# Mixing products with 64 moving columns in place of 128, in an adaptive-layer kernel on eight cores

### What is the reference?

```python
def _L0_cond_ref(x, weights, condition):          # x (64, 32, 512), weights (16, 32, 32)
    W = weights[condition]
    return jnp.einsum('bct,bcd->bdt', x, W)

x = x + _L0_ffn_ref(_L0_cond_ref(x, L0_cond_weights, itok_B_0_15), ...)    # gate, up, silu, down
x = x + _L1_ffn_ref(_L1_cond_ref(x, L1_cond_log_dt, ...), L1_ffn_w, ...)   # convolution over 512, fp8 product
```

### What was edited?

`mix_w` has 64 columns for each group in place of 128. Each mixing product takes these 64 columns as its moving operand, and writes the first 64 of the group's 128 columns in PSUM. The memset of the zero half, its semaphore and the wait on it go. Everything that reads the product's result read only the 64 columns already.

```diff
-        mix_w = sb("mix_w", [P, G, P])
+        mix_w = sb("mix_w", [P, G, MIX_COLS])
...
-        s_bd0 = sem("mix_w_cleared")
...
-            nc.gpsimd.memset(mix_w[:, :, MIX_COLS:], 0.0).then_inc(s_bd0, 1)
...
-                dve.wait_ge(s_bd0, 1)
...
                     for k in range(KT):
-                        last = M(mix_banks[k][:, g * P:(g + 1) * P], x_in[:, g, k * P:(k + 1) * P], mix_w[:, g, :],
+                        last = M(mix_banks[k][:, g * P:g * P + MIX_COLS], x_in[:, g, k * P:(k + 1) * P], mix_w[:, g, :],
                                  start=True, stop=True)
```

### What does the profiler show before the change?

The page is one execution under the profiler, slowest core; times in us unless marked ns, Lnnn a source line. Parts: engine busy times, 40 slices in busy tenths (PEclk is TensorE's granted clock), DMA queues, the critical chain, the costliest instruction groups (busy, mean ns, idle before and its releaser), DMA issues.

```text
span 89.1 us, 2170 instructions; the slowest of 8 cores (86.9 to 89.1 us)
## 1 busy us (share of the span) xinstructions
PE 75.8 (85%) x853; PEld 72.4 (81%) x853; DVE 63.6 (71%) x177; ACT 31.5 (35%) x70; POOL 32.3 (36%) x62
## 2 busy tenths in 40 slices
PE   5991999999799998999999999897049979999820
PEld 5971999989699997999999999786039969999610
DVE  0598733889999999472399999558997697633670
ACT  0600053313034460495624123155928312326500
POOL 4299200184679545332054054918306000000000
PEclk9999569999999999999999999999855699999997
DMA  1979999999999999999980898999997100000024
GB/s 19 201 181 337 336 293 307 328 360 329 367 336 338 332 309 347 352 325 336 309 246 9 243 145 85 215 279 336 161 172 225 42 0 0 11 0 0 0 81 155
DMA packets 8986, 18.82 MB, mean 211 GB/s; under 512 B 1552, under 2 KB 6160, under 8 KB 8848
## 3 DMA queue, kind: packets, MB, share of 16 engines
q0 software_dynamic: 2160, 11.01, 38.9%
q1 hardware_dynamic: 6096, 6.71, 32.8%
q10 hardware_dynamic: 720, 0.97, 3.6%
HBM read 18.12 MB, written 0.57 MB: 210 GB/s over the span
## 4 chain that ended last, share of the span: by engine, by line
PE 48%; DVE 31%; DMA 8%; issue 5%; ACT 3%; SPq 1%; DVEq 0%; ACTq 0%
PE ps_gate L942 8%; PE acc L959 8%; DMA x_in<-x_mix 8%; PE ps_up L942 7%; PE ps_misc L1008 4%; PE ps_up L1008 4%; DVE x_in L582 4%; PE ps_gate L1023 3%; PE acc L1023 3%; PE acc L933 3%; DVE u L878 3%; DVE x_in L871 3%; PE ps_misc L933 2%; PE ps_misc L979 2%; PE acc L986 2%
## 5 line engine op out<-in xcount | busy, mean ns | idle before, releaser
L354 POOL TENSOR_TENSOR h_lo<-x_in,h_hi 128x256 fp32r<-128x256 f32 x13 | 11.7, 903 | 19.0 <-ACT h_hi L460 19.0
L959 PE MATMUL acc<-h_hi,ffn_weights 128*128 128x256 f32 x56 | 14.4, 290 | 0.6 <-DVE h_lo L808 0.4
L959 PE MATMUL acc<-h_lo,ffn_weights 128*128 128x256 f32 x56 | 14.0, 282 | 0.0
L460 ACT ACTIVATE h_hi<-x_in 128x256 fp32r<-128x256 f32 x14 | 5.8, 417 | 22.0 <-DVE x_in L582 22.0
L959 PEld LDWEIGHTS acc<-h_hi,ffn_weights 128*128 128x128 f32 x56 | 10.7, 191 | 1.2 <-issue 0.9
L582 DVE SCALAR_TENSOR_TENSOR x_in<-ps_up,param,x_in 128x256 f32<-128x256 f32 x14 | 6.7, 481 | 5.6 <-PE ps_up L942 3.0
L959 PEld LDWEIGHTS acc<-h_lo,ffn_weights 128*128 128x128 f32 x56 | 10.7, 191 | 0.0
L942 PE MATMUL ps_gate<-y_hi,ffn_weights 128*128 128x256 f32 x56 | 9.6, 290 | 0.0
L942 PE MATMUL ps_up<-y_hi,ffn_weights 128*128 128x256 f32 x56 | 9.0, 283 | 0.0
L942 PE MATMUL ps_gate<-y_lo,ffn_weights 128*128 128x256 f32 x56 | 9.0, 283 | 0.0
L942 PE MATMUL ps_up<-y_lo,ffn_weights 128*128 128x256 f32 x56 | 9.0, 283 | 0.0
(11 more groups left out here) (166 smaller groups left out, 143.4 us busy)
## 6 DMA issues: line engine op xcount, KB each, us to landing
ffn_weights<-weights POOLq DMA_DIRECT2D x13, 768.0 KB, 14.0
toep<-conv_kernel_padded SPq DMA_DIRECT2D x8, 512.0 KB, 12.3
w_raw<-w SPq DMA_DIRECT2D x1, 1024.0 KB, 11.1
x_in<-x_mix SPq DMA_DIRECT2D x2, 256.0 KB, 5.0
x_in<-x_mix ACTq DMA_DIRECT2D x2, 256.0 KB, 7.2
ffn_weights<-weights POOLq DMA_DIRECT2D x1, 512.0 KB, 6.8
x_residual<-x_rows SPq DMA_DIRECT2D x1, 512.0 KB, 8.8
ffn_weights<-weights POOLq DMA_DIRECT2D x1, 256.0 KB, 9.4
```

Of the source, the lines that this page charges most:

```text
L354: nc.gpsimd.tensor_tensor(h_lo[:, j % HBUFS, :], act_h[:, j % HBUFS, :], h_hi[:, j % HBUFS, :].bitcast(F32), ALU.subtract).then_inc(s_hlo, 1)
L460: A(h_hi[:, j % HBUFS, :], act_h[:, j % HBUFS, :], ACT.Copy).then_inc(s_hhi, 1)
L959: last = M(acc_chunk(c), down_w[:, j, c * P:(c + 1) * P], h[:, j % HBUFS, :], start=(j == 0 and part == 0 and first), stop=(j == NJ - 1 an ...
```

### How fast was the old version?

| what | value |
|---|---|
| time, median of 3 runs | 91.69 us (91.64 to 91.82) |
| the profiled execution's own time | 90.93 us |
| its span on the slowest core (core 6) | 89.1 us |
| spans of the eight cores | 86.9 to 89.1 us |
| mean granted TensorE clock, core 6 / the eight | 0.935 / 0.935 to 0.980 |
| TensorE matmul busy | 75.8 us (85%) |
| TensorE weight loads busy | 72.4 us (81%) |
| VectorE busy | 63.6 us (71%) |
| ScalarE, GpSimd busy | 31.5 us, 32.3 us |

### What was predicted before the run?

The prediction took TensorE's mixing stream, paced by its stationary loads, as the bound: a saving of about 0 gave 91.6 us. The range was 90.4 to 92.6 us; slower by over 0.2% had chance 0.31.

### Faster or slower?

The edit cost 2.1% of the run time.

The changed kernel takes 93.35 us (median of 6 runs, 92.83 to 93.63) where the kernel before took 91.75 us beside it; the ratio is 1.0212, with a 95% interval of 1.0169 to 1.0254. It is slower by 1.6 us. (Ratios here leave out runs in which one die of the chip was disturbed, so they are not exactly the ratio of two medians.) The profiled execution took 92.83 us, its span is 91.0 us on core 6, against 89.1 us.

The account below looks back on a forecast made before the run.

Parts of the forecast that it names:

- Pace: Mixing stage: loading 128 stationary columns takes about 105 ns, 210 at half clock, so halving the moving part leaves the pace.
- the other half of the sum: Mixing stage: moving columns cost 0.83 ns each, so 128 take 106 ns at full clock, 213 at half.
- Memset far off the path: The memset that the change removes was held to be far off the path; no size of its own.
- by this sum the pace stays, and the saving is about 0: Mixing stage: load and moving part overlap and both fit 0.213 us; halving only the moving part saves about 0.
- the strongest way to slower: TensorE counts as less busy; low clock lasts some 3 us into the feed-forward loop, losing about 1.5 us: 93.2 us.
- Behind that the loop keeps TensorE busy: Feed-forward loop, from 12.87 us: TensorE stays busy, so time saved in the mixing stage would mostly reach the end.
- A gain would be capped by the landing of the first feed-forward weights, near 11.59 us: Start of feed-forward loop, core 0: if loads overlap more cheaply, up to 1.6 us, capped near 1.3 us: 90.4 us.

### Why was the prediction wrong?

The change made the kernel slower by 1.6 us (93.35 against 91.75 us, ratio 1.0212), because with 64 moving columns TensorE's clock was at its lower level on all eight cores through most of the mixing stage and the first 2.6 to 5 us of the feed-forward loop, while the mixing stream itself, paced by its weight loads, gained nothing: four of its instructions took 0.85 us with 64 columns as with 128. 91.6 us had been predicted, with a range up to 92.6 us.

- **Pace: right.** It was forecast that the load of 128 stationary float32 columns paces the mixing stream and that halving the moving columns leaves the pace. It stayed at 0.213 us an instruction at the lower clock and about 0.112 at the full one. With each product split into two of 64 stationary columns an instruction took 0.054 and 0.029 us, so the load is what paces it. The same run leaves the other half of the sum unsettled: the moving columns were priced at 0.83 ns each, from products of 32 columns at 27 ns each, which makes 53 ns for 64, and 64 passed every 29 ns. Two halves of the array at work side by side would allow that, and so would 27 ns being a fixed cost of an instruction and not a price by the column. The Trainium skill, page "TensorE: Matmul & The Clock Gate", section "LDWEIGHTS (loading the stationary operand)", prices a load at columns / 1.2 ns, 107 ns for 128: the traces agree at the full clock (0.110 to 0.113 us between starts), and show twice that at the lower one (0.213 us).
- **Memset far off the path: right.** With a memset of its size and the wait on it put back, and the narrow products kept, the time stayed at 93.19 us (ratio 1.0194).
- **The step that failed: "by this sum the pace stays, and the saving is about 0", taken as the end of the sum.** It held the clock constant, and so put the clock's term at nothing. The clock's reaction was named as the strongest way to slower, at 1.5 us and 93.2 us, which is within 0.2 us of what came; but slower was given 0.31 in all, and the range ended short of it. The measured size of that term: on core 6, the slowest, the first 16 loop instructions took 3.65 us in place of 2.43, 1.22 us, and the loop started 0.26 us later, 1.48 us together.
- **"Behind that the loop keeps TensorE busy": early in the loop, on the slowest core alone.** Before the change core 6 waited for no weights early in the loop, and the other seven waited 0.18 to 1.61 us for those of the third block. After it none did; what they had lost showed further on, in waits for VectorE among others.
- **A warning was in the trace before.** Its granted clock had fallen to 0.5 in the mixing stage on two cores, and two more ran at that pace, around the waits for input. With 64 columns all eight did. With the same 64 columns read twice, so that 128 move again, the lower level reached no more than 1 us into the loop on any core, and the first product of the state-space kernel, further on in the loop, started at 33.5 to 35.5 us, as before the change (33.8 to 35.8; changed kernel 36.2 to 37.6). This is what shows the cause.
- **A gain would be capped by the landing of the first feed-forward weights, near 11.59 us: in part.** With the products split, which halved the stream, four cores waited for these weights, up to 1.24 us, and three for ScalarE's copy of the products; the loop started at 10.75 to 11.57 us, and the time was 91.39 us, ratio 1.0019 to before. On five cores the first block also ran at the lower level, so this run does not test the cap alone.

Three things stay open. Of core 6's span, 1.9 us longer than before, 0.8 us lie behind TensorE's last instruction, and no run here explains them. With 128 moving columns and no memset the kernel's time came only half of the way back, 92.28 us (ratio 1.0111), with the stage fully restored; waits of 1.1 to 2.6 us for the convolution's table on four cores stand where the rest was lost, and why the table landed later there was not tried. And which part of TensorE's work the clock answers to is not settled: a filler product behind each narrow one streamed more and did not bring the clock back on seven of eight cores (93.77 us), and with the products split the moving columns passed about twice as fast as before the change (64 every 0.029 us at the full clock, in place of 128 every 0.112) and the first block still ran at the lower level, in whole or in part, on five.

The same page of the Trainium skill, section "What's actually happening", says that "the default state is throttled, and activity releases the throttle". The traces agree in direction: on core 7 of the changed kernel the granted clock rose from 0.50 to 1.00 some 4.3 us into the loop, with TensorE at work all the time. But a full busy row does not tell the level: the same core is recorded as busy for 2.50 of 2.50 us from 8.5 us on, and stays at 0.50 beyond 16 us.

### What carries over to other kernels?

Before taking zero or redundant columns out of a matmul stream, read what paces it: if starts stay as far apart as the weight loads allow, there is nothing to gain in the stream, and the padding may be what holds the clock up, as it was here. Read the clock stage by stage and core by core, by the distance between starts. Where some cores already run at the lower level, give a fall on the others a term in the sum: here four cores of eight became eight, and the bill, 1.22 us on the slowest core, came in the stage behind. If the stream must be shorter, try fewer stationary columns for each instruction: here that halved the stream, though the time was only that of the kernel before.

### What did the runs show of the hardware that was not expected?

- Float32 products with 64 stationary columns, alternating between the two halves of the output rows, started at a quarter of the distance of products with 128, not half: 0.029 against 0.112 us at the full clock, 0.054 against 0.213 us at the lower.
- The row of the granted clock can read 1.00 on a core that runs at half pace from its first mixing product on (changed kernel, core 6, 0.213 us an instruction up to 16.8 us).
- Wide products early and wide products late helped in different ways. Late ones, back to back ahead of the loop, brought a fallen clock back on all eight cores by 1.5 us into the loop; early ones kept it from falling, or let it recover ahead of the loop, on six of eight, and where it stayed low, narrow ones left it low for 5 us of the loop.
